# Query rows in one copy, and the last destination's column copied out at a register's offset

## The diff under test

A tile's query window comes in one copy of 128 rows from the first destination on, in place of three (112 rows, 15 rows, and one row at the last destination). The last destination is no longer moved to column 127: it keeps its column, `last - base`, and the register that held its row now holds this distance, on ScalarE in place of SyncE. ScalarE copies 127 columns to `aggT` instead of 126, one copy for each tile's last column with a register in the source, and one copy for both first columns. `phase_borders` subtracts from the share what `aggT` already holds.

```diff
--- before.py
+++ after.py
@@ -662,13 +662,12 @@
 
             def borders():
                 dve.wait_ge(lasted, 1)
-                dve.tensor_scalar(s.last[:, :], s.bank[7][0:1, :], float(QROWS - 1), None, ALU.min).then_inc(bordered, 1)
+                dve.wait_ge(windowed, 4)
                 dve.tensor_copy(ends_f[:, 0:ET, 1], s.bank[7][0:1, 0:ET]).then_inc(bordered, 1)
-                dve.tensor_tensor(base_f, dst_e, s.bank[7][:, :], ALU.is_equal).then_inc(bordered, 1)
-                dve.wait_ge(windowed, 4)
+                dve.tensor_tensor(base_f[0:1, 0:ET], s.bank[7][0:1, 0:ET], ends_f[:, 0:ET, 0], ALU.subtract).then_inc(bordered, 1)
+                dve.wait_ge(bordered, 2)
+                dve.tensor_scalar(s.last[:, 0:ET], base_f[0:1, 0:ET], float(P - 1), None, ALU.min).then_inc(bordered, 1)
                 dve.wait_ge(bordered, 3)
-                dve.scalar_tensor_tensor(out=s.dst_rel[:, :], in0=base_f, scalar=float(P - 1), in1=s.dst_rel[:, :], op0=ALU.mult, op1=ALU.max).then_inc(bordered, 1)
-                dve.wait_ge(bordered, 4)
                 dve.sem_inc(edges_done, 1)
 
             def add_biases():
@@ -1410,16 +1409,13 @@
                         sp.dma_start(key[h * BT:(h + 1) * BT, k, :], s.dst_dram[bass.ds(j * (2 * BT) + k * BT, BT), :]).then_inc(key_in[k], 16)
                 if u % 2 == 0:
                     regs[0] = load_columns(nc, SP, s.base, j * (QUADS * 4) + u * 4, 8, N - 1)
-                    regs[1] = load_columns(nc, SP, s.last, j * (QUADS * 4) + u * 4, 8, QROWS - 1)
                 for k in range(4):
                     slot = (u * 4 + k) % 8
                     if k % 2 == 0:
                         wait(sp, q_done, j * (QUADS * 2) + (u * 2 + k // 2 - 3))
-                    sp.dma_start(q_win[0:SPRAY, slot, :], q_dram[bass.ds(regs[0][slot], SPRAY), :]).then_inc(q_in[slot], 16)
-                    sp.dma_start(q_win[SPRAY:P - 1, slot, :], q_dram[bass.ds(regs[0][slot] + SPRAY, P - 1 - SPRAY), :]).then_inc(q_in[slot], 16)
-                    sp.dma_start(q_win[P - 1:P, slot, :], q_dram[bass.ds(regs[1][slot], 1), :]).then_inc(q_in[slot], 16)
-
-            regs = [None, None]
+                    sp.dma_start(q_win[:, slot, :], q_dram[bass.ds(regs[0][slot], P), :]).then_inc(q_in[slot], 16)
+
+            regs = [None]
             sp.wait_ge(up, 3)
             sp.dma_start(agg_dram[0:NPAD].rearrange("(p t) n -> p t n", p=P), aggT[:, 0, 0:D].unsqueeze(1).to_broadcast([P, NT, D])).then_inc(zeroed, 16)
             for u in range(QUADS):
@@ -1442,19 +1438,18 @@
                 wait_own(act, s, red_done, j * QUADS + u)
                 act.copy(idx[:, g * 8:(g + 1) * 8], s.rel_idx[:, bass.ds(j * (QUADS * 4) + (u * 4 + 24), 8)]).then_inc(idx_ready, 1)
 
-            def write_windows(j, u, base):
+            def write_windows(j, u, base, last):
 
                 for h in range(2):
                     wait(act, agg_done, j * (QUADS * 2) + (2 * (u - BEHIND) + h + 1))
                     bank = agg_bank[h][:, :].rearrange("p (k f n) -> p k f n", k=2, f=FH)
+                    at = j * (QUADS * 8) + 2 * (u * 4 - BEHIND * 4 + 2 * h)
                     for k in range(2):
                         i = u * 4 - BEHIND * 4 + 2 * h + k
                         wait(act, w_step, j * (QUADS * 4) + i)
-                        act.copy(aggT[:, :, bass.ds(base[(i % 8)] + 1, P - 2)], bank[:, k, :, 1:P - 1]).then_inc(w_step, 1)
-                    for k in range(2):
-                        ends = edge_cols[:, :, bass.ds(j * (QUADS * 8) + 2 * (u * 4 - BEHIND * 4 + 2 * h + k), 2)]
-                        i = act.copy(ends, bank[:, k, :, 0:P:P - 1])
-                    i.then_inc(win_done, 1)
+                        act.copy(aggT[:, :, bass.ds(base[i % 8] + 1, P - 1)], bank[:, k, :, 1:P]).then_inc(w_step, 1)
+                        act.copy(edge_cols[:, :, bass.ds(at + (2 * k + 1), 1)], bank[:, k, :, bass.ds(last[i % 8], 1)])
+                    act.copy(edge_cols[:, :, bass.ds(at, 4)][:, :, 0:4:2], bank[:, :, :, 0].rearrange("p k f -> p f k")).then_inc(win_done, 1)
 
             def exponent(j, u):
 
@@ -1481,15 +1476,16 @@
                     if part == "first" and u == BEHIND:
                         act.wait_ge(zeroed, 16)
                     if u % 2 == 0:
-                        regs[0] = load_columns(nc, ACTIVATION, s.base, j * (QUADS * 4) + (u - BEHIND) * 4, 8, N - 1)
-                    write_windows(j, u, regs[0])
+                        base[:] = load_columns(nc, ACTIVATION, s.base, j * (QUADS * 4) + (u - BEHIND) * 4, 8, N - 1)
+                        last[:] = load_columns(nc, ACTIVATION, s.last, j * (QUADS * 4) + (u - BEHIND) * 4, 8, P - 1)
+                    write_windows(j, u, base, last)
                 if has_batch(u, part):
                     if u % 4 == 0:
                         exponent(j, u)
                     if u % 4 == 1:
                         place_alpha(j, u)
 
-            regs = [None]
+            base, last = [], []
             act.copy(idx[:, :], s.rel_idx[:, 0:QUADS * 4]).then_inc(idx_ready, 4)
             turn_selection(0, 0)
             every_step(act, step)
@@ -1597,7 +1593,7 @@
                     wait(pe, prod_done, j * (QUADS * 2) + (2 * u + h - 3))
                     for k in range(2 * h, 2 * h + 2):
                         slot = (u * 4 + k) % 8
-                        wait(pe, q_in[slot], j * (4 * 48) + (u // 2 + 1) * 48)
+                        wait(pe, q_in[slot], j * (4 * 16) + (u // 2 + 1) * 16)
                         i = pe.matmul(q_bank[(2 * u + h) % 4][:, k % 2 * D:(k % 2 + 1) * D], selT[:, u % 2, k, :], q_win[:, slot, :], start=True, stop=True)
                     i.then_inc(q_done, 1)
 
@@ -1649,7 +1645,7 @@
         st = sb("st", [HEADS, BT, EB, 4])
         keys = sb("keys", [P, ENTS])
         same, pen = sb("same", [P, ENTS + 1]), sb("pen", [HEADS, ENTS + 1])
-        once, of_head = sb("once", [HEADS, ENTS]), sb("of_head", [HEADS, D])
+        once, of_head, split = sb("once", [HEADS, ENTS]), sb("of_head", [HEADS, D]), sb("split", [HEADS, ET])
         top, own, run, most, e = (sb(n, [HEADS, ENTS]) for n in ("top", "own", "run", "most", "e"))
         summed = sb("summed", [P, FH, ENTS])
         rows = sb("rows", [P, FULL_C + 1, D])
@@ -1696,7 +1692,8 @@
             step(dve.tensor_tensor(same[:, 1:ENTS], keys[:, 1:ENTS], keys[:, 0:ENTS - 1], ALU.is_equal))
             joined()
             side(dve.tensor_scalar(pen[:, :], same[0:HEADS, :], 1.0, BIG, ALU.subtract, ALU.mult))
-            side(dve.tensor_scalar(pairs(once[:, :])[:, :, 0], same[0:HEADS, 1:ENTS:2], -1.0, 1.0, ALU.mult, ALU.add))
+            side(dve.tensor_scalar(split[:, :], same[0:HEADS, 1:ENTS:2], -1.0, 1.0, ALU.mult, ALU.add))
+            side(dve.tensor_scalar(pairs(once[:, :])[:, :, 1], same[0:HEADS, 1:ENTS:2], -1.0, 1.0, ALU.mult, ALU.add))
             dve.wait_ge(st_in, 16)
 
             def of(w):
@@ -1719,6 +1716,7 @@
             step(dve.tensor_tensor_scan(most[:, ::-1], pen[:, ENTS:0:-1], run[:, ::-1], -BIG, ALU.add, ALU.max))
             step(dve.reciprocal(most[:, :], most[:, :]))
             step(dve.tensor_tensor(own[:, :], own[:, :], most[:, :], ALU.mult))
+            step(dve.scalar_tensor_tensor(out=pairs(own[:, :])[:, :, 1], in0=pairs(own[:, :])[:, :, 1], scalar=1.0, in1=split[:, :], op0=ALU.subtract, op1=ALU.mult))
             marks["share"] = n[0]
             dve.wait_ge(here_in, 16 * 4)
             step(dve.tensor_tensor(after[:, :], here[:, :], after[:, :], ALU.not_equal))
```

## What the kernel has to compute

```python
q_att = jnp.einsum('nhd,rhde->rnhe', q, relation_att)
v_msg = jnp.einsum('nhd,rhde->rnhe', v, relation_msg)
aw_q_edge = q_att[etype, col_idx]
msg_edge = v_msg[etype, row_idx]
attn_score = jnp.sum(aw_q_edge * k[row_idx], axis=-1)
score = attn_score * (relation_pri[etype] / SQRT_DK)
m = jax.ops.segment_max(score, col_idx, num_segments=n)
ex = jnp.exp(score - m[col_idx])
denom = jax.ops.segment_sum(ex, col_idx, num_segments=n)
alpha = ex / denom[col_idx]
agg = jax.ops.segment_sum(alpha[..., None] * msg_edge, col_idx, num_segments=n)
```

## Where the time went without the edit

| what | value |
| --- | --- |
| time, median of 3 | 4873.87 us (4873.45 to 4880.46) |
| time of the profiled execution | 4874.32 us |
| its span | 4872.5 us |
| first and last start of a query product (L1601) | 3473.2 and 4267.7 us |
| last copy of border columns in the loop (L1456) | starts at 4290.6 us |
| L1601 PE, 832 instructions | busy 288.3 us, idle before 208.6 us, of that 205.2 us until query rows landed |
| L1453 ACT, 416 copies of 126 columns | 153.8 us busy, 370 ns each |
| L1393 POOL, 416 gathers | 425.5 us busy, 1023 ns each |

### One profiled run, no edit

The page is one execution under the profiler, slowest core; times in us unless marked ns, Lnnn a source line. Parts: engine busy times, 40 slices in busy tenths (PEclk is TensorE's granted clock), DMA queues, the critical chain, the costliest instruction groups (busy, mean ns, idle before and its releaser), DMA issues. The chain is left out here.

```text
span 4872.5 us, 47694 instructions
## 1 busy us (share of the span) xinstructions
PE 4104.4 (84%) x13931; PEld 2444.4 (50%) x13931; DVE 1501.3 (31%) x3448; ACT 890.8 (18%) x2359; POOL 914.6 (19%) x913
## 2 busy tenths in 40 slices
PE   6669889999999999999988997999577777748594
PEld 3335445555555555555546774555355555534362
DVE  6661000010010001001133334222366666646103
ACT  2100001011010000100023332223133333311121
POOL 4777700000000000000000000000355555500202
PEclk8889999999999999999989998999687888867797
DMA  6894332322222232223320001444666667612232
GB/s 227 281 265 118 93 70 78 104 95 95 94 95 96 84 104 95 95 95 102 102 77 1 0 0 48 132 126 125 204 204 205 205 204 207 203 49 77 71 102 74
DMA packets 370757, 572.58 MB, mean 118 GB/s; under 512 B 76882, under 2 KB 321867, under 8 KB 367326
## 3 DMA queue, kind: packets, MB, share of 16 engines
q1 hardware_dynamic: 265234, 401.32, 26.2%
q0 software_dynamic: 53312, 116.35, 8.1%
q10 hardware_dynamic: 52033, 52.89, 3.8%
HBM read 453.59 MB, written 117.04 MB: 117 GB/s over the span
## 5 line engine op out<-in xcount | busy, mean ns | idle before, releaser
L1393 POOL DMA_INDIRECT c_rows<-kv_dram,c_idx x416 | 425.5, 1023 | 3223.0 <-ACT c_idx L1493 2832.1
L784 PE MATMUL bank<-a_ring,hr 128*128 128x448 f32 (+1 forms) x2100 | 818.1, 551 | 90.3 <-DMA a_ring<-a_dram 87.4
L784 PEld LDWEIGHTS bank<-a_ring,hr 128*128 128x128 f32 (+1 forms) x2100 | 405.2, 194 | 496.9 <-issue 470.3
L698 DVE SCALAR_TENSOR_TENSOR g_scratch<-bank,b_hh,g_scratch 128x448 f32<-128x448 f32 x70 | 47.9, 684 | 1600.3 <-PE bank L809 1600.3
L784 PE MATMUL bank<-a_ring,x 128*128 128x448 f32 (+1 forms) x1400 | 533.8, 542 | 2.9 <-ACT x L490 2.9
L1601 PE MATMUL bank<-c_q_win,c_selT 128*128 128x256 f32 x832 | 288.3, 473 | 208.6 <-DMA c_q_win<-q_dram 205.2
L421 POOL DMA_INDIRECT a_dram<-wt,addr x416 | 410.4, 987 | 195.8 <-issue 111.9
L784 PEld LDWEIGHTS bank<-a_ring,x 128*128 128x128 f32 (+1 forms) x1400 | 265.5, 191 | 267.0 <-issue 263.1
L809 PE MATMUL bank<-hT,w_hh 128*128 128x448 f32 x840 | 350.7, 540 | 2.9 <-DVE g_scratch L702 2.9
L1601 PEld LDWEIGHTS bank<-c_q_win,c_selT 128*128 128x128 f32 x832 | 163.7, 225 | 298.1 <-DMA c_q_win<-q_dram 203.6
L1613 PE MATMUL bank<-c_sel,c_msg 128*128 128x128 f32 x1664 | 251.8, 315 | 35.2 <-DVE c_msg L1512 34.5
(11 more groups left out here) (330 smaller groups left out, 4515.2 us busy)
## 6 DMA issues: line engine op xcount, KB each, us to landing
a_ring<-a_dram SPq DMA_DIRECT2D x140, 1120.0 KB, 5.4
c_q_win<-q_dram SPq DMA_DIRECT2D x416, 112.0 KB
kv_dram<-tab SPq DMA_DIRECT2D x25, 1792.0 KB
a_dram<-zero_row SPq DMA_DIRECT2D x7, 5600.0 KB, 19.7
a_ring<-a_dram ACTq DMA_DIRECT2D x35, 1120.0 KB, 9.5
said<-kw_dram SPq DMA_DIRECT2D x37, 512.0 KB
x_w<-in_L_ffn_w_dram SPq DMA_DIRECT2D x16, 1024.0 KB
g_scratch<-kw_dram SPq DMA_DIRECT2D x19, 512.0 KB, 7.4
```

Of the source, the lines that this page charges most:

```text
L784: mm = pe.matmul(agg_bank[n % 2][f][:, 0:CH], hr[l % 2][0:m, t, f * P:(f + 1) * P], ring[0:m, (n * KGS + g) % AG, t % KG, :], start=(t == ...
L1393: pool.indirect_dma_start(out=rows[:, u, k, :], out_offset=None, in_=kv_dram, in_offset=bass.IndirectOffsetOnAxis(ap=idx[:, u * 4 + k:u * ...
```

## On the chip

Change in run time: -4.2%.

The kernel after takes 4675.38 us (median of four, 4667.16 to 4677.78), against 4876.34 us (median of four, 4873.45 to 4880.46) before: a ratio of 0.9584, 95% interval 0.9568 to 0.9601. It is faster by 201 us. The kernel before was timed again beside the experiments and took 4870.0 and 4871.3 us there, so a difference of some 6 us between a time here and a time there is not the kernel's. The profiled execution's span fell from 4872.5 to 4673.5 us.

What follows compares the result with a forecast made beforehand. The prediction took SyncE's slow issuing of query copies to bound the attention loop's 7.7 us step. With 6.4 us after, 104 steps times 1.3 us save 135 us, giving 4740 us, range 4655 to 4825.

Steps and rivals of the forecast that it cites:

- Where the time would come from: Attention loop: SyncE issues query rows slowly; TensorE waits 91 us in 400 for them, VectorE 114 us for a transpose behind.
- The register reads on SyncE: Attention loop, SyncE: the change takes away half of the register reads, before it 16 registers for each two steps.
- The size of the step after: Attention loop: a step falls from 7.7 to 6.4 us; 104 steps times 1.3 us are 135 us.
- named limits: Attention loop, next after SyncE: VectorE at 5.1 us a step, TensorE near 5.6, and DMA at 0.84 in 6.4 us.
- DMA: the same bytes in 6.4 us would need 0.84 of the engines: Attention loop: DMA listed among the next limits, with the same bytes taking 0.84 of the engines in 6.4 us.
- TensorE's own time: Attention loop: TensorE busy 5.6 us of a step, listed as a next limit near 5.6 us after the change.
- ScalarE's extra work "off the path": Attention loop: one more small copy each half step, about 0.2 us, and eight more register reads per two steps, off the path.
- The borders: Borders behind the loop: two more short VectorE operations, about 1 us.
- The slower side: Attention loop: ScalarE delays the turned selection while query rows and gathers crowd DMA; 0.2 us a step more, 4895 us; chance 0.04.

## Review

### Why the prediction was right, and which term was too small

The main cause of the gain: SyncE's time to issue the query copies set the step of the attention loop. Three copies of a tile started 0.52, 0.51 and 0.42 us apart, 1.45 us a tile and 5.8 us for a step's four tiles. Register reads with the arithmetic on them took 0.9 us a step, key copies 0.5, and SyncE's pause at its loop's turn 0.4, which makes 7.6 of the step's 7.7 us: from 3600 to 4000 us SyncE's records leave about 7 us idle before the change, and 191 after it. With three copies put back into the changed kernel, and nothing else, it took 4846.8 us instead of 4675.4; with one copy put into the old kernel, and nothing else, 4648.3 instead of 4870.0.

- **Where the time would come from: right.** The step named was that query rows are late because SyncE issues slowly, and that VectorE's long wait for a transpose stands behind them in TensorE's order. Both waits, 91 us of TensorE and 114 of VectorE in 400, are gone after the change. That the count of the copies matters, and not their shape, is shown by three even ones of 48, 48 and 32 rows: 4869.7 us, as before the change.
- **SyncE's pause at the turn: not in the prediction.** Behind the branch of its loop SyncE stood still for 2.8 to 3.7 us at each of eleven turns, 36 us together, while code was loaded. With one copy a tile the body is short enough that this doesn't happen. So of the 201 us up to 36 may be this and not the issuing of copies. No run separates the two, but two copies a tile, which don't bring the pause back, took 4692.8 us and three took 4846.8, 154 us more, of which the pauses are 35 at most.
- **The register reads on SyncE: right in sign, and no more than an estimate in size.** With three copies but without the second read the kernel took 4846.8 us, 23 us under the kernel before; 52 reads of 0.53 us are 28 us. ScalarE's copies changed in that run as well, so the 23 us are the net of both.
- **The size of the step after: too small a gain.** The prediction took 6.4 us a step and a gain of 135 us. Measured were 5.78 us a step and 201 us; the time of 4675 us lies inside the range of 4655 to 4825 us, near its fast end. The 6.4 us were picked between named limits and not summed from rows. The term that failed is "DMA: the same bytes in 6.4 us would need 0.84 of the engines", read as a brake. Scaled in the same way, a step of 5.78 us would have needed 0.93; the engines ran at 0.86 in it, and at 0.90 with one copy in the old kernel, in a step of 5.54 us. With a third fewer bytes in the changed kernel the step fell to 5.54 us and no further. The next limit wasn't in the list at all: GpSimd issues four gathers a step at 1.08 + 0.30 us, 5.5 us. That could have been read beforehand: the gathers' row gave 1023 ns each, and the 0.30 us between two lay in the timeline of the kernel before. The sum 4 x 1.33 = 5.3 us would have forecast a gain of up to 104 x 2.4 = 250 us.

```profile
4009.27 0.95 POOL L1393 DMA_INDIRECT c_rows<-kv_dram,c_idx  x1 [0.30 <-issue]
```

- **TensorE's own time was taken as fixed at 5.6 us: wrong.** It fell to 4.66 us a step as the granted clock of the loop rose from 0.82 to 0.94, once the engine no longer stood still for query rows. The query product's mean went from 460 to 401 ns, which is the ratio of the clocks; that of the message sums, from 317 to 295 ns, fell less.
- **ScalarE's extra work "off the path": wrong by some 25 us.** The prediction put one more small copy in each half step and eight more register reads for each two steps at nothing, since ScalarE was a third busy. They fit its idle time, but the loop's body grew from 235 to 275 instructions. Before, ScalarE's loop turned without loading code; now it stands still for 4.4 us (35.0 us in eight times) at a turn, and TensorE waits 2.4 us behind it (21.4 in nine). With one copy put into the old kernel, and ScalarE's old body, it took 27 us less than with the whole change. With that body padded to 299 instructions by increments that nobody waits for, 13.5 of the 27 us came back, and 17.9 of the 24.1 us between the first and the last gather. So half to three quarters of this loss is code; the rest stays open. With a third fewer bytes in the loop the changed kernel took 4642.7 us in spite of the same pause, so the pause costs time only along with the gathers' full bytes.
- **The borders: no cost seen.** They were put at 1 us more; from the last gather to the end the kernel took 612.8 us before and 611.1 us after.
- **The slower side** (ScalarE late with the selection while copies and gathers crowd each other) holds a true part, ScalarE's lateness, at a tenth of the gain.

So the mechanism and the sign were right by reading the queue. That the time fell into the range is in part the range's width: the limit that now holds, GpSimd, was not among those weighed.

### What to carry to other kernels

On SyncE here a copy took much the same time to issue whatever its size; multiply such a time by the copies of a step, add the register reads and the turn of the queue's own loop, and compare with the step before looking at bytes. When one engine's limit is lifted, add up the issue times of every queue, gathers included, to find the next step, and not only the busy shares of the compute engines and the DMA engines. Instructions added to a loop on an idle engine are free only while the loop's body is not loaded anew at each turn: look for instruction packets in the loop's stretch, and for the engine that pauses where they start.

### What the runs showed of the hardware

- **Issue time.** On SyncE a copy of 1 row of 1 KB took 0.23 us to issue, of 15 to 128 rows 0.32 to 0.33 us, with 0.18 to 0.20 us to the next. Splitting a 128 KB window in two cost 17 us over 416 tiles, in three 171 us, of which up to 35 may be the loading of SyncE's longer loop.
- **Register reads.** A read of eight registers from a row in SBUF takes SyncE or ScalarE 0.53 to 0.55 us, and on SyncE before, the first of two took 0.70 us. The source view of the kernel before (ns least/median/most):

```profile
L76 SPq TENSOR_LOAD <-base x52: 690/702/2336, 3464.9 to 4250.6; - x52
L76 SPq TENSOR_LOAD <-last x52: 525/530/548, 3467.3 to 4251.4; - x52
L76 ACTq TENSOR_LOAD <-base x52: 537/549/570, 3518.7 to 4285.6; - x52
```

- **Code in loops.** Instruction packets in 400 us of the loop: 31 before, none with one copy in the kernel before, 44 after, 45 with the padded body, 64 with three copies put back, each about 8 KB (0.36 MB / 44). The trace tells whose they are: in the kernel before one starts in each of the eleven pauses of SyncE behind its branch (2.8 to 3.7 us), in the kernel after two in each of ten pauses of ScalarE (3.9 to 5.0 us). From one branch to the next the trace records 341 instructions of SyncE before, 333 with three copies put back, 237 with two copies and 141 with one; the first two were loaded anew at each turn, the others not. Of ScalarE 275 and 299 were, and 235 were not; TensorE's 302 were not either. The Trainium skill, "Runtime: NRT & Kernel Launch", section "Instruction fetch mechanics", says that a taken branch to code outside the two pages held, each of 256 instructions, has to wait for a load. The pauses behind the branch agree with that; where between 237 and 275 instructions the loading begins on these two engines, and whether it hangs on the length alone, no run here shows.
- **Gathers.** A gather of 128 rows took GpSimd 1.07 us with rows of 1 KB (DMA engines at a share of 0.66) and 1.08 us with rows of 2 KB (at 0.86 and at 0.90), and 0.30 us to the next. In the kernel before, at 0.70, it was 1.02 us.
